# Early-fusion model with routed experts: the places of a routing group move from behind the next scan to ahead of it

**Profiler page.** One profiled execution on the slowest core, in us unless ns is written; L12 is line 12 of the kernel. 1 busy time (PEld: TensorE's weight loads), 2 busy tenths in 40 slices (PEclk: granted clock), 3 DMA queues, 4 the chain that ended last, 5 costly groups with the idle time before them and its releaser, 6 DMA issues.

```text
span 1385.8 us, 27587 instructions
## 1 busy us (share of the span) xinstructions
PE 1331.8 (96%) x9634; PEld 1297.1 (94%) x9634; DVE 794.3 (57%) x1965; ACT 687.9 (50%) x1507; POOL 423.9 (31%) x410
## 2 busy tenths in 40 slices
PE   8989998999989899899999999999999999999997
PEld 8978887899989899899999999999999999999997
DVE  5688886788878887344444445445445445435432
ACT  4644544788867656344344344344334344434432
POOL 1476673211102877831111111111111111111111
PEclk9999999999999999899999999999999999999999
DMA  8393003000001232443212213202213202210100
GB/s 270 130 204 71 0 0 122 1 0 0 0 10 54 78 102 55 138 110 93 74 23 89 75 23 92 65 13 82 75 22 92 66 15 83 70 21 7 11 9 9
DMA packets 91190, 84.96 MB, mean 61 GB/s; under 512 B 41676, under 2 KB 82056, under 8 KB 90872
## 3 DMA queue, kind: packets, MB, share of 16 engines
q1 hardware_dynamic: 46296, 70.14, 16.6%
q0 software_dynamic: 44544, 13.22, 6.6%
q10 hardware_dynamic: 288, 0.79, 0.2%
HBM read 56.90 MB, written 32.56 MB: 65 GB/s over the span
## 4 chain that ended last, share of the span: by engine, by line
PE 60%; DMA 1%; issue 1%; POOL 1%; DVE 1%; ACT 0%; POOLq 0%; SPq 0%; DVEq 0%
PE S L579 7%; PE S L580 7%; PE S L581 7%; PE O L941 7%; PE O L943 6%; PE O L942 6%; PE R L579 6%; PE R L581 6%; PE R L580 6%; PE X L871 1%; POOL xrows L1745 1%; DMA gr<-xrows 1%; DMA xrows<-rows,slot 0%; DVE gxlo L1593 0%; ACT gxhi L1144 0%
## 5 line engine op out<-in xcount | busy, mean ns | idle before, releaser
L1769 POOL DMA_INDIRECT out_h<-ys,tix x69 | 146.1, 2118 | 635.6 <-ACT ys L1191 392.5
L1645 DVE TENSOR_TENSOR hm<-gl,S 128x374 f32<-128x374 f32 (+1 forms) x144 | 78.3, 544 | 330.2 <-ACT gl L1201 330.2
L941 PE MATMUL O<-wohi,mhi 128*124 128x256 f32 (+3 forms) x792 | 224.4, 283 | 0.0
L943 PE MATMUL O<-wohi,mlo 128*124 128x256 f32 (+3 forms) x792 | 222.3, 281 | 0.0
L942 PE MATMUL O<-wolo,mhi 128*124 128x256 f32 (+3 forms) x792 | 222.3, 281 | 0.0
L579 PE MATMUL S<-gxhi,whi 128*128 128x374 f32 (+3 forms) x576 | 193.7, 336 | 6.6 <-DVE gxlo L1593 5.8
L581 PE MATMUL S<-gxhi,wlo 128*128 128x374 f32 (+3 forms) x576 | 193.2, 335 | 0.0
L580 PE MATMUL S<-gxlo,whi 128*128 128x374 f32 (+3 forms) x576 | 193.1, 335 | 0.0
L579 PE MATMUL R<-gxhi,whi 128*128 128x374 f32 (+1 forms) x480 | 160.6, 335 | 0.0
L581 PE MATMUL R<-gxhi,wlo 128*128 128x374 f32 (+1 forms) x480 | 160.2, 334 | 0.0
L580 PE MATMUL R<-gxlo,whi 128*128 128x374 f32 (+1 forms) x480 | 160.1, 334 | 0.0
(11 more groups left out here) (269 smaller groups left out, 3276.3 us busy)
## 6 DMA issues: line engine op xcount, KB each, us to landing
wst<-in_w SPq DMA_DIRECT2D x16, 1368.0 KB, 8.9
wost<-in_wo SPq DMA_DIRECT2D x8, 1280.0 KB
xrows<-wst SPq DMA_DIRECT2D x1, 9275.0 KB, 49.8
pst<-in_patches SPq DMA_DIRECT2D x7, 864.0 KB, 5.9
out_h<-h SPq DMA_DIRECT2D x16, 276.0 KB
gr<-xrows SPq DMA_DIRECT2D x16, 258.8 KB
gr<-xrows SPq DMA_DIRECT2D x24, 128.4 KB
gr<-xrows SPq DMA_DIRECT2D x8, 256.7 KB
```

Of the source, the lines that this page charges most:

```text
L941: nc.tensor.matmul(o, lh, wohi[0:hn, i, :], start=i == 0, stop=False)
L943: ins = nc.tensor.matmul(o, ll, wohi[0:hn, i, :], start=False, stop=i == NH - 1)
L1645: nc.vector.tensor_tensor(hm[i % 2][0:hn, 0:n], gl[i % 2][0:hn, 0:n], banks((S, R)[i % 2], n, hn)[:, 1, :], ALU.mult).then_inc(s["hm_done" ...
L1769: pool.indirect_dma_start(out=out, out_offset=bass.IndirectOffsetOnAxis(tix[j][0:a, t:t + 1], 0), in_=(ys_first if first and j == 1 else y ...
```

**Timings so far.**

| what | value |
|---|---|
| median of 3 runs | 1386.86 us (1386.35 to 1389.06) |
| span of the profiled execution | 1385.8 us |
| PE busy | 1331.8 us (96%) |
| DVE busy | 794.3 us (57%) |
| ACT busy | 687.9 us (50%) |
| POOL busy | 423.9 us (31%) |
| state-space pass, chunk 1 to 15 on PE | from 400.6 to 513.1 us of the span |
| waits of PE, 400 to 660 us, for `gxlo` of DVE (line 1593) | 5.8 us in 3 |
| the same, for `xlo` of DVE (line 560) | 5.7 us in 8 |
| the same, for the choices `m` of DVE (line 1478) | 4.8 us in 5 |
| the same, for the rows `gr` from DRAM (line 871) | 3.1 us in 1 |

**Computes.**

```python
# L1_attn: the state-space layer, 64 sequences of 69 tokens
x_proj = jnp.einsum('bld,nd->bln', x, B_w)          # state_in on PE
h = A * h + u                                       # state_scan on DVE
y = jnp.einsum('lbn,dn->bld', hs, C_w) + x * D_param  # state_out on PE, add_out on DVE
...
# L1_ffn: top-2 routing in 8 groups of 552 tokens, at most C = 140 tokens for each expert and group
logits = jnp.einsum('GSM,ME->GSE', x, router_w)
idx1 = jnp.argmax(raw, axis=-1)                     # choose on DVE
idx2 = jnp.argmax(rest, axis=-1)
p1 = jnp.cumsum(m1, axis=-2) - m1                   # count_tokens on PE
p2 = jnp.cumsum(m2, axis=-2) - m2 + m1_count[:, None, :]
m1 = m1 * (p1 < C).astype(m1.dtype)                 # place on DVE
...
expert_inputs = jnp.einsum('GSEC,GSM->EGCM', dispatch, x)   # here: rows scattered by slot
hidden = jax.nn.gelu(layer_w0, approximate=True) * layer_w1
out = jnp.einsum('EGCM,GSEC->GSM', expert_outputs, combine)
```

**Patch.** On DVE, `place` of a group leaves the even chunk, where it stood behind that chunk's scan, and stands at the end of the odd chunk before it, behind `add_out` and ahead of the split of a part of the expert weights (`split_w`, chunks 2 to 10); the next chunk's scan comes after it. On PE, `count_tokens` of the odd chunk goes ahead of the wait for the scan and of the constant products, which it stood behind. No instruction is added or removed. Chunks 5, 7, 9, 11 and 13 (groups 0 to 4) are touched.

```diff
@@ ssm on PE
                     if u == 0 and c >= ROUTE:
                         pe.wait_ge(s["rt"], (c - ROUTE) // 2 * RT_ALL + RT_TAKEN)
                     logits(c - 3, 1 - u)
+                if u == 1 and ROUTE - 1 <= c < NCH - 1:
+                    count_tokens(g)
                 pe.wait_ge(s["s_scan"], c + 1)
                 keep_streaming(S, STREAM_STEADY if c >= FILLED else STREAM_FILL)
-                if u == 1 and ROUTE - 1 <= c < NCH - 1:
-                    count_tokens(g)
 
@@ ssm on DVE
                 if c:
                     state_scan(c, u)
-                if u == 0 and c >= ROUTE:
-                    place((c - ROUTE) // 2)
                 if live(c, 4):
                     take_logits(c - 4)
...
                     add_out(c - 1)
                 if c == 5:
                     state_nb(1, slice((NCH - 2) * TPC, NTILE))
+                if u == 1 and ROUTE - 1 <= c < NCH - 1:
+                    place((c - ROUTE + 1) // 2)
                 if 2 <= c < 2 + WL_EARLY:
                     split_w(0, c - 2)
```

**Forecast.** PE and DVE were taken to bound each other by turns in the state-space pass. PE's 3.4 us lateness is swallowed, the rows' 2.9 us stays: 1386.86 + 2.9, about 1389.8 us, range 1387.4 to 1393.6.

**Effect.** Run time went up by 0.85%.

The change makes the kernel slower: 1399.47 us (median of 4 runs, 1396.86 to 1403.08) against 1387.86 us of before (4 runs, 1386.35 to 1389.06). The ratio is 1.0085, 95% interval 1.0061 to 1.0109; of 1387.86 us that is 11.8 us, 8.5 to 15.1.

What follows compares the result with a forecast made beforehand.

Steps and rivals of the forecast that it cites:

- the wait ahead of the count: PE in routed odd chunks: idle time before the count grows from 1.00 us to about 2 us, about 3 us in chunk 5.
- could be worse: Side risk: the longer idle time ahead of the count, about 3 us in chunk 5, lowers the granted clock; no size given.
- the sum: Whole kernel: 1386.86 us plus 2.9 us for the later rows of group 5, about 1389.8 us.
- The cost of the constant products on PE's path: State-space pass: products between count and next input products make PE about 3.4 us late by the end of the pass.
- only to trade the order of places and scan: DVE in the pass: place and scan take as long in either order, and the next scan has slack for it.
- PE's lateness would be swallowed by its wait for the rows of group 5: First expert: PE's 3.1 us wait swallows its own lateness; group 5's rows, 2.9 us late, are what stays.
- The 1.3 us from the places to the first scatter: POOL, group 5: the first scatter takes 1.3 us after its places, so it starts near 533.4, 2.9 us late.
- The way to the other side: Constant products mostly fall into waits for DVE, PE under 0.5 us late, rows 1.2 us earlier: 1385.7 us; no separate chance.

**Why the prediction was wrong.**

The main cause of the 11.8 us is TensorE's clock. Before the change PE issued 12 constant products, waited 1.0 to 1.4 us for the choices of DVE in four of the five routed odd chunks and 0.3 us in the last, and the granted clock was 1.00 through the pass. The change takes those products from in front of the wait. PE then stands idle for 1.9 to 3.0 us, the clock falls to 1.2 GHz at the end of this wait or within 1.0 us behind it, in each of the five chunks, and what follows runs slower: the constant products (2.5 to 2.9 us instead of 1.7), the input products and the transposes. With 12 products put in front of the wait again, and the count behind the wait for the scan as before the change, but everything else of the change kept, the clock stayed at 1.00 and the kernel took 1388.32 us, the same as before. Its pass, from DVE's scan of chunk 5 to that of chunk 15, was 10.2 us shorter than with the change.

Point by point:

- The prediction had the idle time right: it expected the wait ahead of the count to grow to about 2 us and to 3 us in chunk 5; it was 1.9 and 3.0 us. The step that failed is what this does to the clock. It was named only as a way in which it "could be worse", for chunk 5 alone, and stood in the sum with nothing. It happened in all five chunks and is worth 10.2 of the 11.4 us by which the pass grew. The trace of before already had such falls, inside the first expert: the granted clock was 0.50 for about 10 us from the end of the 3.07 us wait for the rows on, and it fell again behind a wait of only 1.85 us. These are its rows and a window behind each:

```profile
561.92 1.48 PE L871 MATMUL X<-idt,gr 125*128 125x125 f32 x6 [3.07 <-DMA gr<-xrows]
605.08 0.44 PE L579 MATMUL S<-gxhi,whi 128*128 128x372 f32 x1 [1.85 <-DVE gxlo L1593]
```

```profile
566.00:568.00 2.00, 2.00 (x9) 0.50 0.53 173
606.00:608.00 2.00, 2.00 (x8) 0.50 0.53 117
```

- The cost of the constant products on PE's path was forecast as 3.4 us over the pass. At the full clock it is 2.6 us, by one trace each of two kernels: 79.8 us with 12 products on both sides of the count, 77.2 us with only the places moved and the count left behind its 12 products. The mechanism was right, the size a little high. Against before, the pass with products on both sides is only 1.2 us longer.
- DVE was said only to trade the order of places and scan. With only the places moved, the pass was 1.4 us shorter in the trace (77.2 against 78.6 us), but the kernel took 1387.92 us, no different from before. With only the count moved, the pass took 93.5 us, against 90.0 us for the whole change. How much of this is the new position of the places and how much the clock, which was lower there, is not shown.
- The prediction said that PE's lateness would be swallowed by its wait for the rows of group 5 and that only 2.9 us, by which these rows come later, would stay. That step failed too. The places of group 5 are worked inside the first expert and moved with PE: they ended 15.5 us after PE's first row transposes before the change and 15.2 us after it. The last scatter started 72.9 us after those transposes before and 73.0 us after the change. The wait ahead of row chunk 1 did vanish, which absorbed 3.2 us, but one of 3.15 us appeared ahead of row chunk 2, and the clock fell at other places. In the end the experts took 871.5 to 872.7 us in all six traces, whatever the lateness with which PE came to them, so almost all of it reached the end.
- There was also a miscount: the scatter at 525.99 us is the 57th, and the 61st, the first of group 5, started at 532.11, not near 530.5 us. With that time the same sum gives rows 1.2 us late instead of 2.9. The 1.3 us from the places to the first scatter measured 0.9 us.
- The way to the other side, PE's lateness under 0.5 us and rows 1.2 us earlier, did not occur. With only the places moved POOL did start its scatters earlier, 10.6 us after the scan of chunk 5 instead of 11.9, but the kernel took 1387.92 us: no difference.

The Trainium skill, page "TensorE: Matmul & The Clock Gate", section "HAM oscillation — how this bites in real kernels", describes a loop in which every round contains a wait, so that each round starts with the slow clock again. The five falls here, one in each pair of chunks, are the same pattern, with a wait for DVE in the place of the wait for a DMA. The waits of that loop are about 3 to 5 us; here waits of 1.9 us were enough.

**What to carry to other kernels.**

Products whose results nobody uses may be what holds the clock, and then their place matters more than their number. In front of the wait 12 of them kept the clock at 1.00 and cost nothing that could be measured here; with 12 only behind it the kernel lost 11.8 us. When an order change lengthens an idle time of TensorE by even a microsecond, look up in the trace what followed idle times of that length, and put a fall of the clock into the sum with its price, not into the risks. Measure the slip at a point that all kernels share (here the first row transposes of the experts), and look at what remains from there to the end: a wait that vanishes behind that point, as the 3.07 us here, does not yet show that lateness is absorbed.

**What the runs showed of the hardware that was not expected.**

In the changed kernel the clock fell at idle times of 1.9 us, and in the pass of the kernel before it did not fall at those of 1.4 us. Length alone does not decide it. With the constant products left out of the five routed odd chunks, a wait of 1.83 us left the clock at 1.00, while with only the count moved it fell at one of 1.80 us. In chunk 2, in code that none of these kernels changes, PE waits 2.6 us in every one of the six traces, and the clock fell behind that wait in four of them (0.72 over 410 to 416 us in the change and with only the count moved, 0.56 with only the places moved, 0.54 with no products in the routed odd chunks) but stayed at 1.00 in the other two. The clock stayed low for about 3.4 us in some pairs and for 6.8 us in others. What else decides was not tried.

The clock also explains a pair of results that look odd together. With the count and the places moved, 60 unused products fewer than before make the kernel 6.4 us slower than before, and 60 more make no difference.
